# New slot tables for an attention and expert kernel, and the two normalisation roots moved from VectorE to GpSimd

## What was changed

Three things change. (1) The tables `PE_AT`, `ACT_AT` and `DVE_AT` are new. (2) The stage `ffn` is split in `tu` (tanh product) and `hid` (up product), each with a slot. (3) The two roots and the factor and shift leave VectorE and are done by GpSimd: one `pow`, one Newton step, nine instructions a root on 128 x 3, eight of them one behind the other through a semaphore. VectorE signals the `bn_aggr` results (`mean_ready`, `mean1_ready`); the incoming rows have their own tile `mv1`. On GpSimd `out_root(n-1)` stands between the two `low` and `rows_root(n+3)` behind the second.

```diff
-OUT_STEPS = 3 + 19 + 6 + 2 + 2
-LN_STEPS = 19 + 1
+OUT_STEPS = 3 + 3 + 6 + 2 + 2
+LN_STEPS = 3 + 1
...
-                 10: ["attnT0"], 11: ["attnT1"], 13: ["proj01"], 14: ["proj2"], 15: ["k0"], 16: ["k1"], 18: ["v01"],
-                 19: ["v2"], 25: ["M0"], 26: ["xn2T0"], 27: ["xn2T1"], 29: ["router"], 30: ["gate0"], 32: ["up0"],
-                 33: ["rank"], 34: ["gate1"], 36: ["up1"], 39: ["down01"], 40: ["down2"]}
-        ACT_AT = {1: ["xnT0"], 2: ["xnT1"], 3: ["M1"], 11: ["attnT0", "upper0"], 12: ["attnT1"], 13: ["upper1"],
-                  19: ["v01"], 20: ["v2", "upper2"], 22: ["upper3"], 23: ["xn2-0"], 24: ["xn2-1"], 25: ["xn2-2"],
-                  26: ["M0"], 27: ["xn2T0"], 28: ["xn2T1"], 31: ["tanh0"], 35: ["tanh1"], 42: ["store"],
-                  43: ["xn-0"], 44: ["xn-1"], 45: ["xn-2"]}
-        DVE_AT = {0: ["pieces1"], 4: ["norm0"], 5: ["norm1"], 6: ["norm2"], 8: ["q0"], 9: ["q1"], 10: ["turned0"],
-                  14: ["proj01"], 15: ["proj2"], 16: ["moments"], 17: ["k0", "root"], 18: ["k1", "root"],
-                  19: ["turned1", "root"], 20: ["root"], 21: ["root"], 22: ["root_end"], 24: ["pieces0"],
-                  26: ["rows_add"], 27: ["rows_bn"], 30: ["router"], 31: ["chosen"], 33: ["ffn0"], 34: ["rank"],
-                  35: ["rows_root"], 36: ["rows_root"], 37: ["ffn1", "rows_root"], 38: ["rows_root"],
-                  39: ["rows_root"], 40: ["rows_end"], 41: ["down01", "down2"]}
+                 10: ["attnT0"], 11: ["attnT1"], 13: ["proj01"], 14: ["proj2"], 15: ["k0"], 16: ["k1"], 20: ["v01"],
+                 22: ["v2"], 24: ["xn2T0"], 25: ["xn2T1"], 26: ["M0"], 28: ["router"], 30: ["gate0"], 32: ["up0"],
+                 34: ["rank"], 35: ["gate1"], 38: ["up1"], 41: ["down01"], 44: ["down2"]}
+        ACT_AT = {0: ["xnT0"], 1: ["xnT1"], 3: ["M1"], 11: ["attnT0"], 12: ["attnT1"], 13: ["upper0"], 14: ["upper1"],
+                  20: ["upper2"], 21: ["xn2-0", "v01"], 22: ["xn2-1"], 23: ["xn2-2", "v2"], 24: ["upper3"],
+                  25: ["xn2T0"], 26: ["xn2T1"], 27: ["M0"], 31: ["tanh0"], 33: ["xn-0"], 36: ["tanh1"], 38: ["xn-1"],
+                  40: ["xn-2"], 47: ["store"]}
+        DVE_AT = {0: ["pieces1"], 4: ["norm0"], 5: ["norm1"], 6: ["norm2"], 7: ["q0"], 8: ["q1"], 9: ["turned0"],
+                  14: ["proj01"], 15: ["proj2"], 16: ["moments"], 17: ["k0"], 18: ["k1"], 19: ["turned1"],
+                  24: ["pieces0"], 26: ["rows_add"], 27: ["rows_bn"], 29: ["router"], 30: ["chosen"], 32: ["tu0"],
+                  33: ["hid0"], 35: ["rank"], 37: ["tu1"], 39: ["hid1"], 42: ["down01"], 45: ["down2"]}
...
+            def root(b, mean, ready, fac, shf, done, read):
+                v, y, hv, t_ = (nwt[:, n, :] for n in range(4))
+                pool.wait_ge(ready, TT * (b + 1))
+                if b:
+                    pool.wait_ge(read, TT * b)
+                G.tensor_scalar(v, mean[:, :, 1], EPS, None, ALU.add).then_inc(root_step, 1)
+                steps[0] += 1
+                pool.wait_ge(root_step, steps[0])
+                G.tensor_tensor(y, v, half, ALU.pow).then_inc(root_step, 1)
+                G.tensor_scalar(hv, mean[:, :, 1], EPS, -0.5, ALU.add, ALU.mult).then_inc(root_step, 1)
+                steps[0] += 2
+                pool.wait_ge(root_step, steps[0])
+                G.tensor_tensor(t_, y, y, ALU.mult).then_inc(root_step, 1)
...
+                G.tensor_tensor(t_, t_, hv, ALU.mult).then_inc(root_step, 1)
...
+                G.tensor_scalar(t_, t_, 1.5, None, ALU.add).then_inc(root_step, 1)
...
+                G.tensor_tensor(fac[:], t_, y, ALU.mult).then_inc(done, 1)
+                pool.wait_ge(done, 2 * b + 1)
+                G.tensor_tensor(t_, mean[:, :, 0], fac[:], ALU.mult).then_inc(root_step, 1)
...
+                G.tensor_scalar(shf[:], t_, -1.0, None, ALU.mult).then_inc(done, 1)
+            def out_root(b):
+                root(b, mv, mean_ready, factor, shift, stat_ready, xn2_ready)
+            def rows_root(b):
+                root(b, mv1, mean1_ready, factor1, shift1, stat1_ready, xn_ready)
...
+            G.memset(half, -0.5).then_inc(root_step, 1)
+            steps[0] += 1
+            rows_root(0)
             pool.wait_ge(s_const, 16 * 14)
             residual(0)
             gather(2)
...
                 if n + 2 < NB:
                     low(n + 2, 0)
+                if n >= 1:
+                    out_root(n - 1)
+                if n + 2 < NB:
                     low(n + 2, 1)
                 if n + 3 < NB:
+                    rows_root(n + 3)
                     residual(n + 3)
...
-                elif kind in ("ffn0", "ffn1"):
+                elif kind in ("tu0", "tu1"):
...
+                elif kind in ("hid0", "hid1"):
```

More of the change, by code:

```diff
@@ L24 @@
 EXP_TERMS = 7
-MAGIC = 1597463007.0
 LA = 4
@@ L158, in build @@
         bst = sb("bst", [P, TT, 6])
-        mv = sb("mv", [P, TT, 2])
+        mv, mv1 = sb("mv", [P, TT, 2]), sb("mv1", [P, TT, 2])
         nwt = sb("nwt", [P, 4, TT])
+        half = sb("half", [P, TT])[:, :]
         factor, shift = sb("factor", [P, TT]), sb("shift", [P, TT])
@@ L275, in build @@
         stat1_ready = sem("stat1_ready")
+        mean_ready, mean1_ready = sem("mean_ready"), sem("mean1_ready")
+        root_step = sem("root_step")
         hres_ready = sem("hres_ready")
@@ L617, in _ @@
             pool.wait_ge(s_ids, 16)
+            steps = [0]
             def gather(b):
@@ L973, in _, with moments @@
             V.tensor_copy(ident_b[:, :], ident[:]).then_inc(presets, 1)
-            V.memset(nwt[:, :, :], 0.0).then_inc(presets, 1)
-            dve.wait_ge(presets, 5)
+            dve.wait_ge(presets, 4)
             ln = Steps(dve, d_ln, LN_STEPS)
             ou = Steps(dve, d_out, OUT_STEPS)
-            v, y, hv, t_ = (nwt[:, n, :] for n in range(4))
-            def moments(step, src):
+            def moments(step, src, mean, ready):
                 for t in range(TT):
@@ L987, in moments @@
                 for t in range(TT):
[L988 to L1014, removed]
+                    V.bn_aggr(mean[:, t, :], bst[:, t, :]).then_inc(ready, 1)
             def turn(b, name):
@@ L1050, in stage @@
                     dve.wait_ge(rows_in[b % 2], 32 * (b // 2 + 1))
[L1051 to L1059, removed]
+                    if b:
+                        dve.wait_ge(stat1_ready, 2 * b)
+                    moments(ln, gbuf[b % 2], mv1, mean1_ready)
                     ln.end()
@@ L1081, in stage @@
                     wait_read(dve, b, "proj01", "proj2")
[L1082 to L1090, removed]
+                    if b:
+                        dve.wait_ge(stat_ready, 2 * b)
+                    moments(ou, h1, mv, mean_ready)
                 elif kind == "router":
@@ L1128, in stage @@
                     ou.end()
-                elif kind in ("ffn0", "ffn1"):
+                elif kind in ("tu0", "tu1"):
                     e = int(kind[-1])
-                    gate, up = f"gate{e}", f"up{e}"
+                    gate = f"gate{e}"
                     dve.wait_ge(tanh_done, 2 * b + e + 1)
@@ L1135, in stage @@
                         .then_inc(read_sem(b, gate), 1)
+                elif kind in ("hid0", "hid1"):
+                    e = int(kind[-1])
+                    gate, up = f"gate{e}", f"up{e}"
                     wait_read(dve, b, gate)
@@ L1170, in largest @@
                     .then_inc(a_read, 1)
-            self_k = [2, 2]
-            for name in ("rows_add", "rows_bn") + ("rows_root",) * 5 + ("rows_end",):
+            for name in ("rows_add", "rows_bn"):
                 stage(0, name)
             def period(n):
-                self_k[:] = [2, 2]
                 for k, scored, staged in turns(n):
@@ L1380, in stage @@
                     ins.then_inc(m_full, 1)
-            pe.wait_ge(presets, 5)
+            pe.wait_ge(presets, 4)
             pe.wait_ge(ones_in, 32)
```

## What the kernel has to compute

```python
h = _L0_tok_ref(...)                                   # state-space kernel: 256 rows of 256 for each of 16 batches
h = concatenate([h, take(W, x_txt) + b], axis=1)       # and 128 gathered text rows: 384 rows a batch
h = h + attn(layernorm(h))                             # 16 heads of 16, rotary q and k, softmax, w_out
h = h + moe(layernorm(h))                              # router top 2 of 16 experts, and a shared gated MLP

def layernorm(x, eps=1e-5):
    m, v = mean(x), var(x)
    return (x - m) / sqrt(v + eps)
# shared MLP: silu(x @ sh_gate.T) * (x @ sh_up.T) @ sh_down.T ; silu(g) = 0.5 * g * (1 + tanh(g / 2))
```

## Where the time went without the edit

| | us |
|---|---|
| median of 3 runs | 1551.75 (1550.31 to 1555.77) |
| the profiled execution | 1547.48 |
| its span, first to last instruction | 1545.6 |
| busy: PE, DVE, ACT, POOL | 1136.1, 1050.4, 648.1, 465.4 |

### Its profile

One profiled execution on the slowest core, in us unless ns is written; L12 is line 12 of the kernel. 1 busy time (PEld: TensorE's weight loads), 2 busy tenths in 40 slices (PEclk: granted clock), 3 DMA queues, 4 the chain that ended last, 5 costly groups with the idle time before them and its releaser, 6 DMA issues. The chain is left out here.

```text
span 1545.6 us, 24292 instructions
## 1 busy us (share of the span) xinstructions
PE 1136.1 (74%) x7076; PEld 646.5 (42%) x7077; DVE 1050.4 (68%) x2956; ACT 648.1 (42%) x1548; POOL 465.4 (30%) x459
## 2 busy tenths in 40 slices
PE   0224478888988988889889888898948558888840
PEld 0224223344444444444444444444424346666630
DVE  8997586787787787777877877777723424444448
ACT  0011215555545555655555555555526123333310
POOL 0000312142423323414323233133122326565630
PEclk9957668999999999999999999999969779999985
DMA  6001343323423423343234234252281235555559
GB/s 218 28 28 49 88 105 86 78 80 87 93 77 83 92 74 88 84 89 94 80 73 97 76 81 97 69 83 78 36 185 37 70 86 156 147 163 150 160 191 381
DMA packets 123757, 159.21 MB, mean 103 GB/s; under 512 B 48967, under 2 KB 100311, under 8 KB 122071
## 3 DMA queue, kind: packets, MB, share of 16 engines
q1 hardware_dynamic: 91702, 98.07, 25.7%
q0 software_dynamic: 16128, 35.72, 7.5%
q10 hardware_dynamic: 15824, 24.17, 5.2%
HBM read 92.13 MB, written 67.62 MB: 103 GB/s over the span
## 5 line engine op out<-in xcount | busy, mean ns | idle before, releaser
L1169 DVE TENSOR_REDUCE mx<-bank 128x1 f32<-128x384 f32 x768 | 409.1, 553 | 192.2 <-PE bank L1393 183.9
L783 ACT ACTIVATE EX<-bank 128x384 f32<-128x384 f32 x768 | 370.9, 493 | 399.1 <-PE bank L1406 379.1
L1393 PE MATMUL bank<-KO,QO 96*128 96x384 bf16 x768 | 264.7, 347 | 42.8 <-DVE mx L1169 33.3
L1406 PE MATMUL bank<-QO,KO 99*128 99x384 bf16 x768 | 257.6, 337 | 37.8 <-ACT EX L783 35.0
L653 POOL DMA_INDIRECT x_d<-xn,pos x96 | 93.5, 974 | 272.6 <-DVE pos L1125 248.3
L1417 PE MATMUL bank<-EX,VP 128*32 128x384 f32 x1536 | 172.6, 522 | 0.8 <-ACT EX L783 0.8
L1482 PE MATMUL bank<-moe_arena 128*128 x448 | 120.6, 392 | 39.3 <-ACT moe_arena L838 24.9
L1393 PEld LDWEIGHTS bank<-KO,QO 96*128 96x128 bf16 x768 | 76.4, 100 | 170.1 <-DVE mx L1169 87.7
L633 POOL TENSOR_TENSOR R<-RC 128x768 f32<-128x768 f32 x32 | 47.0, 1468 | 332.6 <-DVE RC L1033 332.6
L691 POOL DMA_INDIRECT y_d<-moe_arena,xm x112 | 109.6, 979 | 117.2 <-DVE moe_arena L1245 83.3
L1235 DVE SCALAR_TENSOR_TENSOR moe_arena<-moe_arena,bank 128x128 f32<-128x128 f32 x112 | 32.2, 288 | 147.2 <-ACT moe_arena L842 147.2
(11 more groups left out here) (190 smaller groups left out, 1881.3 us busy)
## 6 DMA issues: line engine op xcount, KB each, us to landing
qk_d<-TQ SPq DMA_DIRECT2D x64, 288.0 KB, 2.8
moe_arena<-x_d SPq DMA_DIRECT2D x112, 128.0 KB
QO<-qk_d SPq DMA_DIRECT2D x64, 192.0 KB
KO<-qk_d SPq DMA_DIRECT2D x64, 192.0 KB
moe_arena<-y_d SPq DMA_DIRECT2D x12, 1024.0 KB, 7.6
QO<-qk_d SPq DMA_DIRECT2D x64, 96.0 KB
KO<-qk_d SPq DMA_DIRECT2D x64, 96.0 KB
h_d<-h ACTq DMA_DIRECT2D x16, 384.0 KB
```

The lines of the kernel that those rows point to most:

```text
L783: S.activation(EX[:, i % EXN, :], PB[(UNITS * n + i) % 2][:, 0:T], ACT.Exp).then_inc(exp_done, 1)
L1169: V.tensor_reduce(mx[:, t, h:h + 1], PA[(UNITS * b + i) % 3][:, 0:T], AX.X, ALU.max, negate=True)\
L1393: PE.matmul(PA[w % 3][:, 0:T], QO[b % 2][0:OPS, h, t * P:(t + 1) * P], KO[b % 2][0:OPS, h, :], start=True, stop=True).then_inc(a_full, 1)
L1406: PE.matmul(PB[w % 2][:, 0:T], KO[b % 2][0:OPS + 3, h, t * P:(t + 1) * P], QO[b % 2][0:OPS + 3, h, :], start=True, stop=True).then_inc(b_f ...
```

## Measured

The edit saved 4.0% of the run time.

The changed kernel takes 1489.2 us (median of 4 runs, 1488.04 to 1493.86) where the kernel before takes 1553.34 beside it (4 runs, 1550.31 to 1555.77): a ratio of 0.960, interval 0.958 to 0.962, so 64 us less. The prediction, 1476 with a range of 1452 to 1522, holds it; the forecast gain of 76 us was 12 too much. The two profiled executions, 1547.48 and 1493.86, are 53.6 apart: the one of before lies under all its timed runs, the one after is the highest of its four.

What follows compares the result with a forecast made beforehand. TensorE was taken as the bound, idle 6.98 us of each 61.4 us period. Terms 0.4 + 1.3 + 3.2 + 0.5 = 5.4 us, times 14, gave 76 us off 1551.75: 1476 us, range 1452 to 1522.

Steps and rivals of the forecast that it cites:

- The slack of 5.7: Time to hide GpSimd's root: 5.7 us from VectorE's mean and variance at 736.23 to xn2-0 at 741.9.
- the price of two a microsecond: Past 5.7 us of root, ScalarE waits at xn2-0 and again at xn-0, so each microsecond costs two a period.
- that rival: GpSimd's root comes late and the kernel is slower; 8.4 us a root eats the whole gain; chance 0.07.
- (c): Slots 14 to 29: root steps leave VectorE, RC ends sooner, MAX 30 at 751.1 instead of 754.32: 3.2 us a period.
- The rival that the slow clock stays: TensorE's clock falls as before; slots 14 to 29 give 1.6 us, the period 3.8, time 1499; chance 0.24.
- (a): Slots 0 to 3: the second `xnT` copy, which `norm0` waits for, moves up one exponential: 0.4 us a period.
- (b): Slots 7 to 13: `proj01` starts sooner, the `attnT1` copy no longer behind `upper0`: 1.3 us a period, or 0.5.
- (d): Slots 30 to 47: the three `xn` move, mostly beside long TensorE slots: 0.5 us a period, between 0 and 0.7.
- the multiplier: Thirteen full periods, and the part periods around them counted as one more: 14 times 5.4 us is 76 us.
- the sentence on the transfers: `load` and `gather` start some six slots sooner, fall in a DMA share of 0.40 and are wanted a period later.
- The loss that the same rule allowed for the change: GpSimd reads SBUF in eighteen more instructions a period; each can hold one VectorE product up by its own length.

Runs made afterwards that it cites:

- The longer roots: The changed kernel with 5 or 16 more small products in each GpSimd root: 1491.85 us and 1569.64 us.
- The roots alone: The kernel before with the roots moved to GpSimd and all old slots kept: 1510.99 us, ratio 0.976.
- the tables alone: The kernel before with the new slots and the split `ffn`, the two roots staying on VectorE: 1582.26 us, ratio 1.023.
- the held `low`: The kernel before with GpSimd's second `low` held until the root is done and `upper3` moved to slot 26: 1573.95 us, ratio 1.017.
- the sums copy was moved: The changed kernel with load held in periods -1 and 0, old slots from 20 in periods 14 and 15, sums copy in slot 27: 1460.25 us.

## Afterwards

### Why the prediction was right, and where its sum was off

**The root and its cover.** The root was taken as 2.6 us and takes 3.23 (703.72 to 706.95). Eight of the nine instructions take 0.19 to 0.24, as taken; the hand-overs take 0.08; the `pow` takes 0.90, and that is the difference. The slack of 5.7 was 5.3 (703.62 to 708.94). The longer roots showed the slack, and xn2-0 as the place behind it; the price of two a microsecond, with xn-0 as the second place, they did not show. (In that rival the one slow power would have had to take 6.0 us, not 6.4: 8.4 less eight instructions of 0.2 and the hand-overs of 0.8.)

**(c), the largest term.** 3.45 for 3.2. RC comes 4.17 after mean and variance (703.62 to 707.79), where 4.5 was worked out, and `xn2T0` 4.0 after RC, where it was 4.2. The roots alone give 3.05 of it, the tables alone take 3.2 away, and the held `low` shows the reason: a two-input product of VectorE stood behind GpSimd's. What the moved stages add in this stretch is the smaller part. The rival that the slow clock stays was wrong for the stretch behind `xn2T0` and half right for slots 29 and 30: 1.7 us in four periods, some 7 in all. It went when the sums copy was moved and the wait ahead of the router went with it; whether by the idle time or by the other order of the copies was not separated.

**(a) and (b)** came out within 0.1. The working of (b) named the right chain, but made two causes of what is one with two cures.

**(d) was mis-sized**: 1.07 for 0.5, outside its bound of 0.7. The row for it ended at 773.4 and left out the last 0.7 us before EXP 0, in which TensorE is idle for another 0.42. Neither half gives it alone: the stretch takes 19.63 with the roots alone and 19.26 with the tables alone, where the steps of the second root still stand on VectorE in slots 28 to 32. Only both together give 18.42.

**The step that failed is the multiplier.** "The part periods around them counted as one more" made 5.4 us of gain out of what is 18.8 of loss, and the sentence on the transfers (`load` and `gather` "are wanted a period later") costed a transfer by when it is wanted, not by the fill that it runs beside. 14 x 5.4 = 76 was forecast; 72.4 - 18.8 = 53.6 is what the profiles show, and 64 the medians. If the full periods gained 72 in the timed runs too, the ends lost some 8 us there, an estimate from these two numbers. That the mean period came out so near the forecast, 5.6 for 5.4, is in part luck: a plain period gained 6.25, and about 8 us of the thirteen went to the lower clock, in slots 29 and 30 of four periods and at the start of the first. The root in periods 14 and 15 and the load at the start are places where the cover was worked out for a full period and is not there: the root is hidden by RC's chain, which periods 14 and 15 don't have, and the load by a fill that has landed, which it has not in period -1.

**The block and the first call.** The block between VectorE and GpSimd is as the Trainium skill has it ("SBUF — State Buffer", Who interferes with whom), and the traces agree in three kernels (1.46 and 1.16 in two of them, 1.34 in the third). The loss that the same rule allowed for the change did not come: RC's first product, which has two inputs in SBUF, starts at 706.77 beside the root's last instruction (706.72) and takes 0.55, as in the earlier trace rows, and so in all thirteen full periods, beside a root step or not. The 6 us that the Trainium skill ("GPSIMD Engine Reference", 2.1 Instruction dispatch) gives for the first call of freshly loaded code did not show at the root: the first `pow` runs at 161.63 for 0.90, 0.08 after the instruction ahead of it. Whether these instructions need code loaded at all, no row shows.

### What to carry to other kernels

When an instruction on a few elements takes as long as a large one on another engine, look at what that engine does in the same microsecond: moving the small work away is worth more than its own time, but moving the large work may only find the next victim. Where an order of slots is tuned for the steady period, walk the first and the last periods too, with the stages that are missing there, and ask of every transfer that starts sooner what it now runs beside. Undo edits one at a time and also together: two that cut one chain look worthless alone, and two of which one makes the other possible look harmful alone.

### What the runs showed of the hardware

GpSimd's time for an element-wise instruction on 128 x 3 is 0.19 to 0.25 us, and 0.89 for `pow`, over 32 roots. As 128 x 768 take 1.47, three elements would take some 0.01 if the time grew with their number alone, so nearly all of the 0.19 must be fixed (an estimate from these rows). A single-input copy of VectorE (128 x 24 bf16, L1161 of the kernel with `low` held) also took 0.74 us and ended within 0.05 of GpSimd's first `low`, where the same form took 0.18 two instructions later beside the second `low`; why only the first was held stays open. The lower clock, once there, did not last a fixed time: 3.4 us in a full period, 13.7 in period 14 (from 1036.6), and 3.4 to 13.7 in that period of kernels with the same work there. What sets its length stays open.
